# Transposing c and the output gate ahead of tanh in a two-layer convolution, with h kept transposed

**Trace summary.** The page is one execution under the profiler, slowest core; times in us unless marked ns, Lnnn a source line. Parts: engine busy times, 40 slices in busy tenths (PEclk is TensorE's granted clock), DMA queues, the critical chain, the costliest instruction groups (busy, mean ns, idle before and its releaser), DMA issues.

```text
span 81.6 us, 1922 instructions
## 1 busy us (share of the span) xinstructions
PE 69.8 (86%) x718; PEld 58.5 (72%) x718; DVE 53.2 (65%) x170; ACT 37.3 (46%) x131; POOL 45.4 (56%) x77
## 2 busy tenths in 40 slices
PE   4959999999999995799994899999488829999940
PEld 4759778787888783688864688887365629999930
DVE  4032364896796689979669956966995992014580
ACT  0591556775677574367745566774455100000000
POOL 4978878992999899600999000089909920000000
PEclk9999999999999999999999999999999995799997
DMA  0999999970259999988986997149704606413376
GB/s 13 248 266 253 277 235 349 199 231 24 40 83 216 150 221 203 212 215 162 200 201 162 259 210 161 31 111 222 242 3 102 187 0 155 127 24 152 113 294 220
DMA packets 12344, 13.82 MB, mean 169 GB/s; under 512 B 7584, under 2 KB 8784, under 8 KB 12144
## 3 DMA queue, kind: packets, MB, share of 16 engines
q1 hardware_dynamic: 10256, 9.05, 44.1%
q0 software_dynamic: 1488, 4.20, 22.0%
q10 hardware_dynamic: 592, 0.47, 2.2%
HBM read 7.03 MB, written 1.97 MB: 110 GB/s over the span
## 4 chain that ended last, share of the span: by engine, by line
PE 67%; DVE 19%; DMA 4%; ACT 3%; issue 2%; ACTq 0%; DVEq 0%
PE p_gates L461 12%; PE p_gates L457 12%; PE p_gates L464 11%; PE p_hT L470 7%; PE p_skip L476 6%; PE p_dw L540 6%; DVE cell L388 5%; PE p_gates L540 4%; PE p_hT L540 4%; DVE h L393 4%; DMA mi<-in_mask_in 4%; PE p_hT L471 3%; DVE prod L383 3%; DVE y L416 3%; DVE turned L407 2%
## 5 line engine op out<-in xcount | busy, mean ns | idle before, releaser
L196 POOL DMA_DIRECT2D y<-turned x20 | 10.4, 528 | 15.5 <-DVE turned L407 15.2
L457 PE MATMUL p_gates<-wg,xa 128*128 128x192 f32 x64 | 16.3, 340 | 0.9 <-DVE wg L374 0.9
L461 PE MATMUL p_gates<-wg,hT 112*128 112x192 f32 x60 | 16.9, 364 | 0.0
L383 DVE TENSOR_TENSOR prod<-cell 128x96 f32<-128x96 f32 x32 | 9.4, 294 | 10.6 <-ACT cell L326 10.2
L326 ACT ACTIVATE cell<-p_gates 128x192 f32<-128x192 f32 x32 | 10.6, 331 | 12.5 <-PE p_gates L464 12.2
L464 PE MATMUL p_gates<-wg,xr 112*128 112x192 f32 x64 | 16.1, 339 | 0.0
L470 PE MATMUL p_hT<-ident,h 128*112 128x128 f32 x32 | 10.2, 320 | 4.8 <-DVE h L393 4.7
L476 PE MATMUL p_skip<-hT,wk 112*96 112x128 f32 x64 | 12.4, 274 | 0.4 <-ACT hT L336 0.2
L470 PEld LDWEIGHTS p_hT<-ident,h 128*112 128x112 f32 x32 | 4.2, 133 | 11.3 <-DVE h L393 8.7
L399 DVE TENSOR_TENSOR y_rows<-p_skip,xa 96x128 f32<-96x128 f32 x32 | 11.8, 369 | 0.0
L307 POOL COPY y<-turned 32x1024 f32<-32x1024 f32 (+1 forms) x12 | 11.4, 951 | 0.6
(11 more groups left out here) (56 smaller groups left out, 76.9 us busy)
## 6 DMA issues: line engine op xcount, KB each, us to landing
y<-turned POOLq DMA_DIRECT2D x15, 128.0 KB, 4.3
toep<-table SPq DMA_DIRECT2D x4, 384.0 KB, 16.1
toep<-table POOLq DMA_DIRECT2D x4, 384.0 KB, 10.8
y<-turned SPq DMA_DIRECT2D x12, 128.0 KB, 5.0
out<-o_rows SPq DMA_DIRECT2D x5, 256.0 KB, 2.0
xa<-in_x_a SPq DMA_DIRECT2D x1, 1024.0 KB, 11.1
xa<-in_x_a SPq DMA_DIRECT2D x1, 512.0 KB, 6.6
xr<-in_x_r SPq DMA_DIRECT2D x1, 512.0 KB, 12.1
```

What stands on the lines that cost most here:

```text
L383: nc.vector.tensor_tensor(prod[s][:, :], cell[s][:, 2 * FEAT:4 * FEAT], cell[s][:, 0:2 * FEAT], ALU.mult).then_inc(multiplied[s], 1)
L457: nc.tensor.matmul(p_gates[s][:, 0:GATES], xa[:, t, s], wg[:, 0, :], start=True, stop=False)
L461: nc.tensor.matmul(p_gates[s][:, 0:GATES], hT[s][:, :], wg[0:KH, 1, :], start=False, stop=False)
```

**Starting point.**

- median time: 82.82 us
- profiled execution: time: 83.44 us
- profiled execution: span: 81.6 us
- mean granted clock of TensorE: 0.974 of full
- TensorE busy: 69.8 us (86%)
- VectorE busy: 53.2 us (65%)
- ScalarE busy: 37.3 us (46%)
- GpSimd busy: 45.4 us (56%)
- sigmoid (L326): 331 ns, 32 times
- tanh (L331): 245 ns, 32 times
- first and second transposition of h (L470, L471): 320 and 272 ns, 32 times each
- copies of h^T on ScalarE (L336, L338): 267 and 255 ns
- GpSimd's copies of two rows (L307): 1066 ns, 9 times
- additions of 512 columns out of PSUM (L452): 693 ns
- last product of the recurrence starts: 62.34 us
- first depthwise matmul starts: 66.82 us

**Computes.**

```python
h = conv(x, w_i2s * mask, width 3)            # 192 gate channels, all rows
def step((_h, c), h_row):                     # 16 rows, one after the other
    s = conv1d(_h, w_s2s, width 3) + h_row    # _h: 48 channels x 16 columns x 16 images
    o, f, i, g = split(sigmoid(s), 4)
    c = f * c + i * g
    _h = o * tanh(c)
x = x + conv1x1(all _h, w_skip * mask) + b_skip
out = sum over n of bn_n(depthwise_conv(x, w_n))   # 13x13, 5x5, 7x7, dilated 7x7 and 3x3
```

**Change tried.** The recurrence: c and the output gate stand side by side in one tile (the gates' order is now o, f, i, g) and are transposed together by one matmul; tanh works on the transposed c, out of PSUM; VectorE multiplies it by the transposed gate twice, once into the tile of the centre and once, a column over, into that of the left neighbour. ScalarE copies the centre, a column over, to the right neighbour. Left and right neighbours share one matmul, the centre goes with the rest of the input. The order of the matmuls and of VectorE's work changes with it: rows are turned in halves a row later, between state and residual. Around it: GpSimd's copies to the own quadrant are made transfers (shift 0), the last row is turned whole, and its own quadrants are copied by ScalarE and VectorE.

```diff
-COPIED = ((0, 2), (2, 4), (4, 6), (6, 7))
-SENT = 4, 5
+COPIED = ((0, 2), (2, 4), (4, 6))
+WHOLE, PART = 6, 3
...
-        def copy_rows(eng, lo, hi, quads, copied):
-
-            for s in range(STREAMS):
-                eng.wait_ge(row_turned[s], hi)
+        def copy_rows(eng, lo, hi, quads, shifts, copied):
+
+            for s in range(STREAMS):
+                eng.wait_ge(row_turned[s], 2 * hi)
             for home in range(HOMES):
                 for quad in quads:
                     k = (quad - home) % QUADS
-                    if k == 0:
+                    if k not in shifts:
                         continue
                     eng.dma_start(
                         y[32 * quad:32 * (quad + 1), lo + k:hi + k, 32 * home:32 * (home + 1)].rearrange(
@@ -201,14 +202,20 @@
 
         def copy_last(eng, home, shifts):
 
-            eng.wait_ge(last_turned[home], STREAMS)
+            eng.wait_ge(row_turned[1], 2 * RP)
+            eng.wait_ge(row_turned[0], 2 * RP)
             for k in shifts:
                 quad = (home + k) % QUADS
                 eng.dma_start(
                     y[32 * quad:32 * (quad + 1), RP - 1 + k, 32 * home:32 * (home + 1)].rearrange(
                         "p c s b -> p (c s b)"),
-                    y[32 * home:32 * (home + 1), RP - 1, 32 * home:32 * (home + 1)].rearrange(
-                        "p c s b -> p (c s b)")).then_inc(last_copied[home], 16)
+                    turned[32 * home:32 * (home + 1), RP - 1].rearrange("p c s b -> p (c s b)")).then_inc(
+                    last_copied[home], 16)
+
+        def kept(home, s):
+
+            rows = slice(32 * home, 32 * (home + 1))
+            return y[rows, RP - 1, rows, s], turned[rows, RP - 1, :, s]
 
...
-                copy_rows(sp, lo, hi, (0, 1), y_copied[0])
+                copy_rows(sp, lo, hi, (0, 1), (0, 1, 2, 3), y_copied[0])
+            copy_rows(sp, RP - 2, RP - 1, (0, 1), (0, 1), y_copied[0])
+            copy_rows(sp, RP - 2, RP - 1, (0, 1), (2, 3), y_copied_far[0])
             copy_last(sp, 0, (1, 2))
-            copy_last(sp, 2, (1, 2, 3))
+            copy_last(sp, 1, (3,))
+            copy_last(sp, 2, (2, 3))
...
-                copy_rows(pool, lo, hi, (2, 3), y_copied[1])
-                for home in range(HOMES):
-                    rows = slice(32 * home, 32 * (home + 1))
-                    nc.gpsimd.tensor_copy(
-                        y[rows, lo:hi, rows].rearrange("p r c s b -> p r (c s b)"),
-                        turned[rows, lo:hi].rearrange("p r c s b -> p r (c s b)")).then_inc(y_kept, 1)
+                copy_rows(pool, lo, hi, (2, 3), (0, 1, 2, 3), y_copied[1])
+            copy_rows(pool, RP - 2, RP - 1, (2, 3), (0, 1), y_copied[1])
...
-                nc.scalar.activation(cell[s][:, FEAT:], p_gates[s][:, 0:GATES], ACT.Sigmoid).then_inc(acted[s], 1)
+                nc.scalar.activation(cell[s].rearrange("p a n -> p (a n)")[:, MID:MID + GATES],
+                                     p_gates[s][:, 0:GATES], ACT.Sigmoid).then_inc(acted[s], 1)
 
             def tanh(s, t):
 
-                act.wait_ge(c_ready[s], t + 1)
-                nc.scalar.activation(tanh_c[s][:, :], cell[s][:, 0:FEAT], ACT.Tanh).then_inc(tanh_ready[s], 1)
-
-            def h_out(s, t):
-
                 act.wait_ge(transposed[s], t + 1)
-                nc.scalar.copy(hT[s][:, :], p_hT[s][0:KH, 0:PIX]).then_inc(h_left_centre[s], 1)
-                if t < LAST:
-                    nc.scalar.copy(xr[MID:KH, t + 1, s, 0:SHIFTED], p_hT[s][MID:KH, BS:PIX]).then_inc(h_right[s], 1)
+                nc.scalar.activation(tanh_cT[s][MID:KH, :], p_coT[s][0:FEAT, 0:PIX], ACT.Tanh).then_inc(
+                    tanh_ready[s], 1)
+
+            def sides(s, t):
+
+                act.wait_ge(h_centre[s], t + 1)
+                nc.scalar.copy(h_sides[s][MID:KH, 0:SHIFTED], xr[0:FEAT, t + 1, s, BS:PIX]).then_inc(h_right[s], 1)
 
             act.wait_ge(cleared, 1)
             gates(0, 0)
+            gates(1, 0)
             tanh(0, 0)
-            gates(1, 0)
-            h_out(0, 0)
             tanh(1, 0)
+            sides(0, 0)
+            sides(1, 0)
             for t in range(1, H):
                 gates(0, t)
-                h_out(1, t - 1)
+                if t > 1:
+                    sides(1, t - 1)
                 tanh(0, t)
                 gates(1, t)
-                h_out(0, t)
+                if t < LAST:
+                    sides(0, t)
                 tanh(1, t)
-            h_out(1, LAST)
 
             act.wait_ge(bias_spread, 1)
             nc.scalar.copy(bias_g[:, :], p_dw[1][:, 0:NG]).then_inc(bias_ready, 1)
+            act.wait_ge(row_turned[0], 2 * RP)
+            act.wait_ge(y_padded, 2)
+            for home in range(HOMES):
+                nc.scalar.copy(*kept(home, 0)).then_inc(last_kept[home], 1)
             copy_last(act, 0, (3,))
-            copy_last(act, 1, (1, 2, 3))
+            nc.scalar.copy(*kept(2, 1)).then_inc(last_kept[2], 1)
+            copy_last(act, 1, (1, 2))
+            copy_last(act, 2, (1,))
 
...
             def products(s, t):
                 dve.wait_ge(acted[s], t + 1)
 
-                nc.vector.tensor_tensor(prod[s][:, :], cell[s][:, 2 * FEAT:4 * FEAT], cell[s][:, 0:2 * FEAT],
-                                        ALU.mult).then_inc(multiplied[s], 1)
+                nc.vector.tensor_tensor(
+                    prod[s].rearrange("p (a n) -> p a n", a=2),
+                    cell[s].rearrange("p a n -> p (a n)")[:, KH:KH + 2 * FEAT].rearrange("p (a n) -> p a n", a=2),
+                    cell[s][:, :, 0:FEAT], ALU.mult).then_inc(multiplied[s], 1)
 
             def state(s, t):
                 dve.wait_ge(multiplied[s], t + 1)
-                nc.vector.tensor_tensor(cell[s][:, 0:FEAT], prod[s][:, 0:FEAT], prod[s][:, FEAT:],
+                nc.vector.tensor_tensor(cell[s][:, 0, 0:FEAT], prod[s][:, 0:FEAT], prod[s][:, FEAT:],
                                         ALU.add).then_inc(c_ready[s], 1)
 
             def hidden(s, t):
                 dve.wait_ge(tanh_ready[s], t + 1)
-                nc.vector.tensor_tensor(h[s][:, MID:KH], cell[s][:, 4 * FEAT:], tanh_c[s][:, :],
-                                        ALU.mult).then_inc(h_ready[s], 1)
+                nc.vector.tensor_tensor(xr[0:FEAT, t + 1, s, :], tanh_cT[s][MID:KH, :], p_coT[s][MID:KH, 0:PIX],
+                                        ALU.mult).then_inc(h_centre[s], 1)
+                if t < LAST:
+                    nc.vector.tensor_tensor(h_sides[s][0:FEAT, BS:PIX], tanh_cT[s][MID:KH, 0:SHIFTED],
+                                            p_coT[s][MID:KH, 0:SHIFTED], ALU.mult).then_inc(h_left[s], 1)
 
             def residual(s, t):
 
                 dve.wait_ge(skip_ready[s], t + 1)
                 nc.vector.tensor_tensor(
-                    y_rows[s][:, :, :, t % 2].rearrange("c b x -> c x b"),
-                    p_skip[s][0:C, 0:PIX].rearrange("c (x b) -> c x b", b=BS),
-                    xa[0:C, t, s].rearrange("c (x b) -> c x b", b=BS), ALU.add).then_inc(y_ready[s], 1)
-
-            def turn(s, r):
+                    y_rows[s][:, t // 2 % 2, t % 2].rearrange("c x b -> c (x b)"), p_skip[s][0:C, 0:PIX],
+                    xa[0:C, t, s], ALU.add).then_inc(y_ready[s], 1)
+
+            def turn(s, r, lo, hi):
 
                 dve.wait_ge(y_ready[s], 2 * r + 2)
-                nc.vector.transpose(turned[:, r, :, s].rearrange("p c b -> p b c"),
-                                    y_rows[s][:, :, :, :].rearrange("p b x r -> p b (x r)")).then_inc(
-                    row_turned[s], 1)
-
-            def turn_last(s):
-
-                dve.wait_ge(y_ready[s], H)
-                for home in range(HOMES):
-                    rows = slice(32 * home, 32 * (home + 1))
-                    nc.vector.transpose(y[rows, RP - 1, rows, s].rearrange("p c b -> p b c"),
-                                        y_rows[s][rows].rearrange("p b x r -> p b (x r)")).then_inc(
-                        last_turned[home], 1)
+                nc.vector.transpose(turned[:, r, :, s, lo:hi].rearrange("p c b -> p b c"),
+                                    y_rows[s][:, r % 2, :, :, lo:hi].rearrange("p r x b -> p b x r")).then_inc(
+                    row_turned[s], 2 * (hi - lo) // BS)
 
             for s in range(STREAMS):
                 products(s, 0)
                 state(s, 0)
+            for s in range(STREAMS):
                 hidden(s, 0)
             for t in range(1, H):
                 for s in range(STREAMS):
                     products(s, t)
                     state(s, t)
+                    r = (t - 3) // 2
+                    if 0 <= r < WHOLE_FROM:
+                        half = (t - 3) % 2 * BS // 2
+                        turn(s, r, half, half + BS // 2)
+                    if t == 2 * WHOLE_FROM + 3:
+                        turn(s, WHOLE_FROM, 0, BS)
                     residual(s, t - 1)
+                    if t == LAST - 1:
```

(155 more changed lines are left out.)

**After the run.** The kernel now needs 3.1% more time.

The changed kernel takes 85.79 us (median of 11 runs, 84.75 to 87.23), the kernel before 83.22 us beside it (10 runs, 82.21 to 85.17). The ratio is 1.0307, 95% interval 1.0247 to 1.0368: about 2.6 us slower. The profiled execution took 85.02 us with a span of 83.2 us at a granted clock of 0.979.

The account below looks back on a forecast made before the run. The recurrence was taken to bound the changed stretch, at 1.69 us a slot. From 82.82 us, 2.3 us less over 27 slots and 0.8 us less behind them gave 79.7 us; predicted 79.8 us, likely 77.8 to 82.4 us.

Parts of the forecast that it names:

- GpSimd's copies cost the old recurrence about 5 us: 27 slots: 5.2 us excess over undisturbed 1.58 us slots, mostly from GpSimd's copies stretching VectorE's state addition; transfers remove it.
- VectorE's order of work makes a loop: Recurrence: VectorE finishes one stream's products, state, residual and hidden before the other's products; hidden waits for transposition and tanh.
- VectorE's loop takes 1.65 us: VectorE's loop per slot: 0.30 products to state, 0.93 to hidden, 0.21 and 0.21 for the hidden products.
- the way through the side matmul and the sigmoid: Recurrence: the way through side matmul, sigmoid and products sets the slot at 1.69 us, 45.6 us over 27 slots.
- the loop's last one: VectorE's loop: the second hidden product, overlapping, holds VectorE 0.21 us before the next products.
- The transposition of a finished row fits beside tanh: Recurrence: the residual and the half transposition fit in the 0.93 us from state's start to hidden's.
- The way from the last product to the depthwise stage shrinks to 3.7 us: Behind the recurrence: 4.5 us becomes about 3.7, by one transposition per stream and one quarter-height copy; 0.8 us less.
- The strongest way to the other side: Hidden products cost 369 ns like the residual, holding VectorE 0.28 us each: slot about 1.83 us, kernel ending at 83.5 us.
- the loop with such products: VectorE's loop if hidden products take 369 ns: slot put at about 1.83 us, loop 49.4 us over the slots.

**Why the prediction was wrong.**

Forecast were 79.8 us (77.8 to 82.4) and a faster kernel; measured were 85.79 us and a ratio of 1.0307.

**The main cause is the new recurrence, with a smaller share of transfers that wait for its rows.** A slot is one row of one stream, and 27 of them lie between the marks compared here. With GpSimd's copies kept and only the recurrence and last row changed, the kernel took 1.0484 of the time before; with the transfers alone changed it took 0.974. An undisturbed slot grew from 1.59 us on the mean to 1.74 us, set by VectorE's loop, which over 27 slots is 4 us, and whole transpositions in four late slots added 1.2 us. With the transfers alone the 27 slots took 43.27 us, with the new recurrence as well 48.40 us: those 5.1 us eat all of the 4.6 us that GpSimd's copies had cost them. Even with all copying of the own quadrants of rows 0 to 6 left out, the changed kernel took 1.0268 of the time before.

- *GpSimd's copies cost the old recurrence about 5 us.* Right: with the transfers alone, the last product started at 57.76 us and not at 62.34, 4.6 us earlier.
- *VectorE's order of work makes a loop, as each product now waits for a transposition and tanh.* Right as a mechanism. Without the second product the slot was 1.61 us, and with it moved to ScalarE 1.64 us.
- *VectorE's loop takes 1.65 us, and the way through the side matmul and the sigmoid sets the slot at 1.69 us.* Wrong: the loop sets it, at 0.30 + 0.92 + 0.21 + 0.31 = 1.74 us, which is 1.2 us more over 27 slots (27 x 1.735 = 46.8 us, where 45.6 us was forecast). The other way does not bind: without VectorE's second product the products followed the sigmoid, and the slot was 1.61 us. The term that failed is the loop's last one, from the left product to the next products: 0.21 us forecast, 0.31 us measured. With tanh moved to the partitions of the other operands it fell to 0.19 us and the slot to 1.62 us. The Trainium skill, "VectorE: DVE Perf Modes", section "Two Vector instructions with no wait between them", says that an instruction starts only when all earlier ones have finished if an input starts in another group of 32 partitions than the last read of that memory did. By that rule, the trace agrees: products that read SBUF from partition 0, behind a product that read it from 64, waited for its end, and no longer did when both read from 0.
- *The transposition of a finished row fits beside tanh.* Right for a half, 0.42 us in slots of 1.74 us. Wrong for a whole one, 0.66 us: four slots took 1.94 to 2.14 us, 1.2 us together, and the slot with the bias work 2.14 us, another 0.4 us.
- *The rows ahead stay as they are.* Not forecast as a term; the product of row 2 came 0.72 us later (15.17 for 14.45 us). In the profiles of the experiments that keep the new order of work it came anywhere between 13.90 and 15.81 us, so what part of this the change makes is not shown.
- *The way from the last product to the depthwise stage shrinks to 3.7 us.* Wrong: 5.09 us. Without the own quadrants' transfers it was 68.14 - 64.17 = 4.0 us, near the forecast, and with GpSimd's copies in their place 3.98 us. The forecast never asked when the transfers land. Turned row 5, which is sent with row 4, is complete one row later, GpSimd issued their transfers from 57.74 us on in place of 53.30, and the last one needed landed about 1.1 us after TensorE could have begun.
- The misses add up: 1.2 + 1.2 + 0.4 in the slots, 1.4 behind them, 0.7 ahead, less 0.2 in the depthwise stage, is 4.7 us, the difference between the forecast 3.1 us down and the 1.6 us up of the two profiled spans.

The strongest way to the other side was named as products of 369 ns; they took 289 ns. The kernel went there by other steps. Two small slips of the sums: they give 79.7 and not 79.8 us, and the loop with such products would be 1.79 us, where 1.83 us was put.

**The second bound.** Three edits shortened the slot: the left product left out (1.61 us), made by ScalarE (1.64 us), and tanh moved to other partitions (1.62 us). In their profiled executions, of 86.12, 85.5 and 86.46 us, the last product started 3.3 to 5.0 us earlier, but the first depthwise matmul only at 68.04, 67.52 and 68.98 us, against 68.66 us in the changed kernel, each time behind a transfer. Their fastest executions took 82.97, 82.94 and 84.25 us, where the fastest of the changed kernel's eleven took 84.75 us; so the shorter slot does show in the time, and how long those executions waited for a transfer is not on record. With the own quadrants' transfers left out and the slot left at 1.74 us the ratio to the kernel before moved only from 1.0307 to 1.0268; with the left product made by ScalarE as well it fell to 0.9834. So there is a second bound, worth about 1.1 us in the changed kernel's profile and more behind a shorter slot, but how much of the gain it takes back stays open. Two things that feed it were not taken apart. SyncE's queue issued its first transfer of rows behind the table loads, at 38.40 us in the changed kernel, but at 42.39, 41.92 and 43.22 us in the profiles of the three shortened slots. And turned row 5 is complete a row later: in the kernel before with the transfers alone, where it is not, a transfer also ended the wait, but at 64.37 us.

**What to carry to other kernels.**

When a chain is split over engines that work in program order, write down one engine's whole loop, every gap between starts taken from the same pair of operand places, and not only the latency of the chain. A copy moved from an engine to the transfer queues is free only if its rows are ready early: ask of each batch when it is issued and when it lands, and be wary of a change that finishes rows later than before (no run here moved that row alone). If shortening the bound does not move the end, look for a second one that ends close behind it, remove both in one run, and set the profiled execution beside the times of the others: here the fastest were up to 3.2 us faster than the one in the profile.

**What the runs showed of the hardware that was not expected.**

- VectorE's overlap of neighbours depends on where their operands start: 0.31 us between starts with SBUF inputs at partition 64 and then 0, 0.19 us with both at 0, and 0.21 us between the two hidden products, with both at 64.
- GpSimd's copies stretch only some of VectorE's work. During one, products and state, both inputs in SBUF, took 1.14 and 1.01 us in place of 0.26 and 0.21, while the residual and the two hidden products, with one input in PSUM, kept 0.29 and 0.28 us. The Trainium skill, "SBUF — State Buffer", section "Who interferes with whom", says that a VectorE instruction with two SBUF inputs contends with a GpSimd instruction that reads SBUF, and one with at most one such input, outside the two-port modes, does not; these rows agree.
- A zero fill on GpSimd stretched a multiplication by a column on VectorE from 0.23 to 1.72 us, and the product queued behind it to 1.58 us; both ended with the fill, at 34.0 us. The same fill left other products at 0.26 us.
- In seven of the nine profiles TensorE enters the depthwise stage at half its clock, the kernel before among them. The first 64 matmul records took 3.42 us in the kernel before, after 1.5 us of waiting, and 3.25 us in the changed kernel, after 2.4 us; after 5 to 7 us of waiting for transfers, with the slot shortened, they took 3.64 us. The granted clock was 0.5 (1.2 GHz) for most of them. With GpSimd's copies put back, and with the left copy on ScalarE and the own quadrants left out, they took 1.95 and 1.96 us at full clock after 1.3 us of waiting. The same 1.3 us with only the own quadrants left out gave 3.41 us, so the wait alone does not settle it.
